# A recommendation tower: the layers of a pair moved into the next first half, the gram banks spread over the turns, and the first ids loaded in parts

### What does this kernel compute?

```python
e = stack([tbl_f[ids[:, f]] for f in range(26)], axis=1)       # (2048, 26, 128)
combined = concatenate([dense[:, None, :], e], axis=1)          # (2048, 27, 128)
interactions = einsum('bfd,bgd->bfg', combined, combined)[:, iu0, iu1]   # 351 a sample
h = concatenate([dense, interactions, dense], axis=1)           # (2048, 607)
h = maximum(h @ W_top1 + b_top1, 0)                             # 512
h = maximum(h @ W_top2 + b_top2, 0)                             # 256
y = h @ W_top3                                                  # (2048, 1), all float32
```

### What does the change do?

TensorE's list (`pair`). Layer 1, 2 and 3 of pair i - 2 now stand in pair i: layer 1 behind selections 1, 3 and 5 and the fifth turn, layer 2 behind selection 6 and behind the first half, layer 3 behind the first turn of the second half. The second half takes two gram banks behind each of the first four turns, where before it took four banks behind each of the first two. Pair 2 now stands outside the loop. VectorE's list follows. In the first pair the selections stand ahead of the turn of their step, three of them ahead of the first. The first ids come in three DMAs, of features 0 to 1, 2 to 4 and 5 to 7, the first ahead of the tables. The last tile's store and read back are issued half by SyncE and half by ScalarE.

```diff
 def selections(q, first, second):
-    n, early = NQ, 0 if first else EARLY if second else 1
-    if not (first or second):
+    if first:
+        starts = [0] + [FIRST + p * (SEL - FIRST) // (NQ - 1) for p in range(NQ)]
+        return range(starts[q], starts[q + 1])
+    n, early = NQ, EARLY if second else 1
+    if not second:
...
             sp.dma_start(index[:, :], ids).then_inc(s_index, 16)
+            load_first_ids(0)
...
-                if k == 0:
-                    load_ids_all(0, 0)
-                if k == 2:
+                if k < 2:
+                    load_first_ids(k + 1)
+                if k == 4:
                     load_ids_all(1, 1)
...
-            store(NP - 1, 1)
-            read_back(NP - 1, (1,))
+            store(NP - 1, 1, js=(0, 1))
+            read_back(NP - 1, (1,), chunks=(0, 1))
...
                 for q in range(NQ):
+                    if first:
+                        for k in selections(q, first, second):
+                            select(i, k, first, second)
                     turn(i, 0, q, first)
...
-                    for k in selections(q, first, second):
+                    if q == 4 and not (first or second):
+                        layer1(i - 2, 3)
+                    for k in selections(q, first, second) if not first else ():
                         select(i, k, first, second)
-
-                if second:
-                    pe.wait_ge(s_weights, 112)
-                    pe.wait_ge(s_wdense, 1)
-                    pe.wait_ge(s_dense, 32)
+                        if k in (1, 3, 5) and not second:
+                            layer1(i - 2, k // 2, first=third)
+                        if k == 6 and not second:
+                            layer2(i - 2, both, (0,))
+                if not (first or second):
+                    layer2(i - 2, both, (1,))
                 for q in range(NQ):
                     turn(i, 1, q, first)
-                    if q < 2:
-                        for b in range(4 * q, 4 * q + 4, 2):
-                            if not first:
-                                layer1(i - 1, b // 2, first=second)
-                            gram(i, 0, (b, b + 1))
+                    if last and q in (1, 2, 3):
+                        layer1(i - 1, q - 1)
+                    if q < NG // 2:
+                        gram(i, 0, (2 * q, 2 * q + 1))
...
-                    if q in (2, 3) and not (first or last):
-                        layer2(i - 1, both, (q - 2,))
-                    if q == NQ - 1 and not (first or last):
-                        layer3(i - 1, both)
-                    if q >= NQ - M2 and last:
-                        layer2(i - 1, both, (q - NQ + M2,))
+                    if q == 0 and not (first or second):
+                        layer3(i - 2, both)
+                    if last and q == 3:
+                        layer1(i - 1, 3)
+                        layer2(i - 1, both, (0,))
+                if last:
+                    layer2(i - 1, both, (1,))
...
+            act.wait_ge(s_prods, 2 * NP * NG)
+            store_quarter(act, 1, (2, 3))
+            act.wait_ge(s_stored[1], 64 * NP)
+            load_chunks(act, (1,), (2, 3))
...
+            make_onehot(0, 0, 0, first=True)
             for k in range(SEL):
                 split(k)
-                make_onehot(0, 0, k, first=True)
+                if k + 1 < SEL:
+                    make_onehot(0, 0, k + 1, first=True)
...
+            def pair(i, b, last=False):
+                own = slice(0, PAIR)
+                for k in range(RING, SEL + RING):
+                    if k < SEL:
+                        make_onehot(i, b, k)
+                    elif not last:
+                        make_onehot(i + 1, 1 - b, k - SEL)
+                    if k in (4, 6):
+                        relu1(i - 2, own, k // 2 - 2)
+                    if k == 7:
+                        relu1(i - 2, own, 2)
+                        relu1(i - 2, own, 3)
+                    if k in (8, 9):
+                        relu2(i - 2, own, k - 8)
+                result(i - 2, 2 * (i - 2), own)
```

More of the change, by code:

```diff
@@ L44 @@
 EARLY = 2
+FIRST = 3
+PARTS = (0, 2, 5, SEL)
 NGATHER = F - SEL
@@ L151, in program @@
         s_ids_all = [sem(f"s_ids_all{b}") for b in range(2)]
+        s_first_ids = [sem(f"s_first_ids{n}") for n in range(len(PARTS) - 2)] + [s_ids_all[0]]
         s_onehot = sem("s_onehot")
@@ L167, in program, with store_quarter, load_chunks @@
         s_passed = sem("s_passed")
+        def store_quarter(queue, a, js):
+            for j in js:
+                dst = square.rearrange("(f g) s -> f g s", g=F)
+                lo = a * T + j * GS
+                queue.dma_start(dst[:, :, lo:lo + GS], prods[a][C * j:C * j + C, F * j:F * j + F, :])\
+                     .then_inc(s_stored[a], 16)
+        def load_chunks(queue, tiles, chunks):
+            at, n = tiles[0] * T, len(tiles) * T
+            for c in chunks:
+                done = s_last[min(c, NCH - 1)] if tiles == (1,) else s_pairs
+                k = min(RPC, C - 1 - c * RPC)
+                if c < NCH:
+                    src = bass.AP(square.tensor, C * RPC * c * PAIR + at,
+                                  [[C * PAIR, k], [PAIR, HALF], [1, n]])
+                    queue.dma_start(pairs[0:k * HALF, c, at:at + n], src).then_inc(done, 16)
+                else:
+                    src = bass.AP(square.tensor, HALF * PAIR + at, [[PAIR, HALF], [1, n]])
+                    queue.dma_start(pairs[KP - HALF:KP, NCH - 1, at:at + n], src).then_inc(done, 16)
         block = ctx.enter_context(nc.Block())
@@ L176, in load_ids_all, with load_first_ids @@
                 sp.dma_start(ids_all[b].rearrange("p k s -> p (k s)"), src).then_inc(s_ids_all[b], 16)
+            def load_first_ids(n):
+                ks = slice(PARTS[n], PARTS[n + 1])
+                src = ids_t[0:1, ks.start * PAIR:ks.stop * PAIR].to_broadcast([128, (ks.stop - ks.start) * PAIR])
+                sp.dma_start(ids_all[0][:, ks, :].rearrange("p k s -> p (k s)"), src)\
+                  .then_inc(s_first_ids[n], 16)
             def load_weights():
@@ L201, in _, with store @@
                     sp.dma_start(dense[:, 0:PAIR], x_t[:, 0:PAIR]).then_inc(s_dense, 16)
-            def store(i, a, first=False):
+            def store(i, a, first=False, js=range(4)):
                 sp.wait_ge(s_prods, (2 * i + a + 1) * NG)
@@ L209, in store, with read_back @@
                     sp.wait_ge(s_pairs, 64 * i)
[L210 to L216, removed]
+                store_quarter(sp, a, js)
+            def read_back(i, tiles, first=False, chunks=range(NCH + 1)):
                 for a in tiles:
@@ L224, in read_back @@
                     sp.wait_ge(s_h1, M1 * i)
[L225 to L233, removed]
+                load_chunks(sp, tiles, chunks)
             def pair(i, b, first=False, second=False, last=False, late=False):
@@ L418, in _, with pair @@
             both = slice(0, PAIR)
-            def pair(i, first=False, second=False, last=False):
+            def pair(i, first=False, second=False, third=False, last=False):
                 if second:
@@ L456, in _ @@
             pair(1, second=True)
-            with pe.Fori(2, NP - 1) as i:
+            pe.wait_ge(s_weights, 112)
+            pe.wait_ge(s_wdense, 1)
+            pe.wait_ge(s_dense, 32)
+            pair(2, third=True)
+            with pe.Fori(3, NP - 1) as i:
                 pair(i)
@@ L533, in pair @@
                 for q in range(NQ):
+                    if first:
+                        for k in selections(q, first, second):
+                            if k + 2 < SEL:
+                                high_bits(k + 2)
+                            keep_selected(i, k, first)
                     keep(i, 0, q, first)
@@ L541, in pair @@
                         keep_selected(i, 0)
-                    for k in selections(q, first, second):
-                        if first and k + 2 < SEL:
-                            high_bits(k + 2)
+                    for k in selections(q, first, second) if not first else ():
                         keep_selected(i, k, first)
@@ L548, in pair @@
                     keep(i, 1, q, first)
-                    if q < 2:
-                        keep_prods(i, 0, range(4 * q, 4 * q + 4), first=first)
+                    if q < NG // 2:
+                        keep_prods(i, 0, (2 * q, 2 * q + 1), first=first)
             for k in range(2):
@@ L580, in make_onehot @@
             def make_onehot(i, b, k, first=False):
-                if k == 0:
+                if first and k in PARTS:
+                    dve.wait_ge(s_first_ids[PARTS.index(k)], 16)
+                elif k == 0:
                     dve.wait_ge(s_ids_all[b], 16 * (i // 2 + 1) if isinstance(i, int) else 8 * (i - b) + 16)
@@ L586, in make_onehot @@
                     dve.wait_ge(s_sel, SEL * i + k - RING + 1)
-                elif k == 0 and not first:
```

(25 more changed lines are left out.)

### Where does the old version spend its time?

The page is one execution under the profiler, slowest core; times in us unless marked ns, Lnnn a source line. Parts: engine busy times, 40 slices in busy tenths (PEclk is TensorE's granted clock), DMA queues, the critical chain, the costliest instruction groups (busy, mean ns, idle before and its releaser), DMA issues.

```text
span 538.9 us, 7469 instructions
## 1 busy us (share of the span) xinstructions
PE 402.7 (75%) x2832; PEld 374.3 (69%) x2832; DVE 184.7 (34%) x146; ACT 192.0 (36%) x361; POOL 275.6 (51%) x294
## 2 busy tenths in 40 slices
PE   0750329568696879959895989679894969689997
PEld 0640229557485879859885879579784959689997
DVE  3970216105042352234243344216223414326102
ACT  1430115334242524334341535145432524345440
POOL 6777734646546555656555655755564635600000
PEclk9965559968799879969897899869996979969999
DMA  8852201842115231513224221513151411302021
GB/s 261 244 175 54 55 26 34 238 100 71 40 36 148 50 83 33 144 46 81 56 56 127 62 74 39 153 37 90 39 147 41 81 40 39 67 16 48 1 50 33
DMA packets 62821, 43.30 MB, mean 80 GB/s; under 512 B 51508, under 2 KB 55435, under 8 KB 61778
## 3 DMA queue, kind: packets, MB, share of 16 engines
q1 hardware_dynamic: 53586, 24.16, 17.6%
q0 software_dynamic: 9216, 18.89, 13.1%
HBM read 37.27 MB, written 5.76 MB: 80 GB/s over the span
## 4 chain that ended last, share of the span: by engine, by line
PE 59%; another core or an unknown queue 22%; issue 8%; ACT 6%; DMA 3%; SPq 1%; DVE 1%; ACTq 0%
PE p_gram L344 21%; PE p_sel L324 19%; PE p_mlp L365 7%; PE p_turn L305 5%; PE p_mlp L402 3%; PE p_mlp L359 2%; DMA prods<-in_table 2%; ACT feats L487 2%; ACT feats L508 2%; ACT prods L523 1%; ACT high L492 1%; DMA square<-prods 1%; PE p_mlp L414 0%; DMA pairs<-square 0%
## 5 line engine op out<-in xcount | busy, mean ns | idle before, releaser
L277 POOL DMA_INDIRECT rows<-in_table,index x288 | 275.0, 955 | 195.8 <-issue 77.5
L594 DVE TENSOR_TENSOR onehot<-ids_all,p_rows 128x2048 fp32r<-128x2048 int32 x64 | 145.0, 2283 | 158.8 <-remote 75.9
L324 PE MATMUL p_sel<-onehot,high 125*128 125x256 f32 x512 | 143.9, 313 | 61.0 <-ACT feats L508 38.6
L324 PEld LDWEIGHTS p_sel<-onehot,high 125*128 125x128 f32 x512 | 109.4, 214 | 61.2 <-issue 61.1
L324 PE MATMUL p_sel<-onehot,low 125*128 125x256 f32 x512 | 140.1, 305 | 13.9 <-issue 13.9
L344 PE MATMUL p_gram<-feats 128*108 128x104 f32 x1024 | 126.5, 284 | 28.0 <-issue 14.9
L344 PEld LDWEIGHTS p_gram<-feats 128*108 128x108 f32 x1024 | 120.9, 197 | 37.7 <-issue 21.6
L324 PEld LDWEIGHTS p_sel<-onehot,low 125*128 125x128 f32 x512 | 109.7, 214 | 18.8 <-issue 18.8
L487 ACT ACTIVATE feats<-p_turn 128x512 f32<-128x512 f32 (+1 forms) x80 | 83.1, 1047 | 85.2 <-remote 61.1
L523 ACT ACTIVATE prods<-p_gram 108x416 f32<-108x416 f32 x128 | 65.4, 518 | 109.5 <-PE p_gram L344 71.8
L508 ACT ACTIVATE feats<-p_sel 128x128 f32<-128x128 f32 x128 | 40.7, 439 | 122.5 <-remote 74.8
(11 more groups left out here) (29 smaller groups left out, 81.0 us busy)
## 6 DMA issues: line engine op xcount, KB each, us to landing
ids_all<-in_ids_t SPq DMA_DIRECT2D x8, 1024.0 KB
square<-prods SPq DMA_DIRECT2D x64, 87.8 KB
rows<-in_table,index POOLq DMA_INDIRECT x288
prods<-in_table SPq DMA_DIRECT2D x8, 448.0 KB
pairs<-square SPq DMA_DIRECT2D x14, 117.0 KB
dense<-in_x_t SPq DMA_DIRECT2D x1, 896.0 KB
pairs<-square SPq DMA_DIRECT2D x7, 104.0 KB
wpairs<-in_w_pairs SPq DMA_DIRECT2D x1, 702.0 KB
```

The lines of the kernel that those rows point to most:

```text
L277: pool.indirect_dma_start(out=rows[a][:, f, :], out_offset=None, in_=tables[f], in_offset=bass.IndirectOffsetOnAxis(ap=index[:, (2 * i + a ...
L324: mm = pe.matmul(p_sel[k % 2][:, 0:PAIR], part[k][0:VP, c, :], hot, start=(c == 0 and part is high), stop=(c == VC - 1 and part is low))
L594: nc.vector.tensor_tensor(onehot[k % RING][:, :, :], at, of, ALU.is_equal).then_inc(s_onehot, 1)
```

### What were the times without the change?

| what | before |
|---|---|
| median of 3 runs | 538.69 us (531.59 to 541.02) |
| time of the profiled execution | 540.67 us |
| span of the profiled execution | 538.9 us |
| TensorE matmul busy | 402.7 us (75%) |
| GpSimd busy | 275.6 us (51%) |
| ScalarE busy | 192.0 us (36%) |
| VectorE busy | 184.7 us (34%) |
| mean granted TensorE clock | 0.86 |

### Did it help?

Change in run time: +6.4%.

The changed kernel takes 568.89 us (median of 10 runs, 566.34 to 574.38) against 540.75 us before in the same sessions (10 runs, 531.59 to 552.60): a ratio of 1.0639, 95% interval 1.0573 to 1.0705. It is slower by 6%. The ratio compares the means of the executions within 1.5% of the fastest of their kernel, 535.4 and 569.7 us; six of the ten of before lie above that, and so does its profiled one.

What follows compares the result with a forecast made beforehand. The prediction took TensorE to bound the kernel from the third pair on: 538.7 - 11 (layer 1 in waits) + 3 (alternation) - 2.5 (end queues) - 3 (start-up) = 525 us, range 512 to 539 us.

Steps and rivals of the forecast that it cites:

- the slow issue inside a selection comes near the load of the next ids, and stays: In each pair's selections: TensorE's slow issue, 1.83 us before one matmul, near the next ids' load, was expected to stay.
- Layer 1 between the selections fills ScalarE's waits, 11 us off: Behind the start-up: layer 1 fills most of about 14 us of TensorE's waits for ScalarE's selection copies, 11 us off.
- Alternation costs 3 us for ScalarE: Second half: alternating turns and gram banks adds new waits on ScalarE, half a microsecond a pair, 3 us in six pairs.
- The layers delay the gathers' buffers, 542 us at worst: Rival: layers among selections delay gathers' buffers and read back, ScalarE binds second halves by 3 us a pair; slower had 0.07.
- 3 us from the start-up: Start-up: the first one-hot begins earlier, though TensorE's slow issue sets the pace afterwards; 3 us off.
- 2.5 us from two queues at the end: Kernel's end: two queues halve the issue of the four stores (3.24 us) and of the read back, 2.5 us off.

### Why was the prediction wrong?

I forecast 525 us, faster, with 0.07 for slower. It came out at 568.9 us.

**The main cause.** Long unbroken runs of GpSimd's indirect gathers hold back TensorE: its matmuls are recorded on time and complete late, in the changed kernel's loop by up to about 10 us (a gram bank recorded to 344.9 us raised its semaphore at 354.71 us). I call such a stretch, in which TensorE's signals stay away, a hole. The change takes the layers out of the second half, so that the turns there come 2 to 4 us apart in place of 7. Each turn frees the rows of four gathers, which take 5.0 us to issue; the backlog joins into runs of 12 and 10 gathers a pair, where the kernel before had one run of 10. With the gathers left out behind the first pair, both kernels take the same time, 415.8 us before and 415.3 us changed, and no signal of TensorE behind the gathers is more than 0.02 us late; with all gathers they take 540.8 and 568.9 us. So the loss is in what the gathers cost: 13.6 us a pair before and 21.0 us changed, in pairs 3 to 6. With the layers put back between the turns in the order of before, so that the turns stand 7 us apart again, and all the rest as changed, the loss fell from 6.4% to 2.7% and a pair of the loop from 65 to 67 us to 57 to 61 us. That gathers are the cause is shown by leaving them out; that it is the length of their runs fits every reordering, but no run changed that length alone.

**The larger step that failed: "the slow issue inside a selection comes near the load of the next ids, and stays".** In each pair of the kernel before TensorE issues slowly for a while inside a selection (1.83 us ahead of one matmul). I put this down to the load of the next ids, the wrong neighbour, and its change at nothing. In the last pair of the kernel before there is no such load, and TensorE still paused 3.56 us at 468 us, in a run of 9 gathers; and in the changed kernel the first hole (341 to 355 us) has no DMA traffic but the gathers. Instruction fetches aren't it either: in the changed kernel's trace the queue for instructions moves one packet of 8 KB between 293 and 498 us, with several holes in those four pairs. It is the cost of the gathers, and it didn't stay: it grew from 13.6 to 21.0 us a pair, with two holes in place of one.

**"Layer 1 between the selections fills ScalarE's waits, 11 us off": the other step that failed.** I took the waits of selections for ScalarE's copies (38.6 us) for time that other matmuls could fill, and those of the loop for waits of about 1.20 us. The loop had only four, of 0.85, 1.20, 3.70 and 4.81 us. Without the later gathers of the kernel before only 1.7 us of the 38.6 is left. A late signal of an earlier matmul delays the copy, and the trace names the copy. A matmul put into such a gap waits in the same queue; I take it that this is why it gains nothing. Without gathers a pair of the loop takes 44.1 us before and 44.6 us changed: there were no 11 us to win.

**"Alternation costs 3 us for ScalarE."** The size fits: without gathers the loop's pairs are slower by 0.5 us each, though that is the whole change and not the alternation alone. With gathers the alternation is not what hurts: with the gram banks back in fours and all else as changed, the kernel took 585.7 us.

**"The layers delay the gathers' buffers, 542 us at worst."** The rival to my forecast asked only whether GpSimd's rows come too late, and whether ScalarE binds the second half. No turn of the loop waited for its rows, and without gathers ScalarE bound nothing (44.6 us a pair for 44.1). It is the gathers coming early and close that costs.

**"3 us from the start-up."** Nothing stayed of it: the second pair (pair 1, counted from 0) starts at 115.3 us after and 115.5 before, though the first selection began 5.4 us earlier (10.6 for 16.0 us). Without the later gathers the second pair starts at 83.1 us changed and 91.2 before, so the gathers took this gain too; GpSimd's longest runs of all stand there, 22 gathers changed and 36 before. Pair 3 starts 9.2 us earlier, but one pair's layers less are done by then; the last pair pays 7.0 us back.

**"2.5 us from two queues at the end."** The part from the end of the last gram's copy to the start of the last copy of y took 14.0 us before and 14.3 after. The stores' issue fell from 2.4 us on the chain to 1.7, their landing grew from 3.2 to 4.0. The chain of the changed kernel there (start us, us, what):

```profile
551.96 1.69 ACTq L180
553.65 0.04 issue
553.69 3.99 DMA square<-prods
557.67 0.02 issue
557.69 0.02 SPq L252
557.71 0.05 issue
557.75 2.66 DMA pairs<-square
```

### What carries over to other kernels?

Before filling a wait, check what the waited-for engine was itself waiting for: if an idle engine starts its copy long after the record of the matmul ends, the gap isn't a scheduling gap. An engine off the critical path that is fed by others' progress can change its pattern when the order changes; write down what its work will look like in time (here, turns 7 us or 2 to 4 us apart against 5.0 us of gathers). And the cheapest way to know whether a background stream costs anything is to leave it out: two such runs settled here what four schedules could not.

### What did the runs show of the hardware?

- 252 indirect gathers, whose DMA share is under 0.2 and whose rows no turn waited for, cost 122 us of 538 us of a kernel that TensorE bounds.
- In a long run TensorE's signals come far apart: the four transposes of a turn, 0.6 us elsewhere, took from 345.78 to 350.71 us in the loop and from 53.0 to 62.8 us in the first pair (kernel before; they are recorded to 31.8 us, so their signal came 31 us late, in a run of 36 gathers), and a bank of eight matmuls, 0.8 us elsewhere, from 344.80 to 349.74 us (changed kernel). A signal was 0.7 us late 3.5 us into one run and another still on time 4.7 us into the next. In the changed kernel the hold ended 2.4 to 2.5 us after the end of the last gather's issue (354.7 us for 352.4, 370.2 us for 367.7).
- With gathers in the pair the clock also falls: 0.86 before and 0.835 changed, 0.96 without them. In the hole that starts at 341 us it is 1.00 until 347.6 us and 0.5 from there to 361.2 us. The Trainium skill's page "TensorE: Matmul & The Clock Gate" (section "What's actually happening") says that inactivity lowers the clock; the trace agrees, as the clock falls behind the start of that hole and so follows from it.
- The Trainium skill's page "SBUF — State Buffer", section "Who interferes with whom", says that a DMA never contends with a compute engine. Leaving the gathers out made the kernel faster by 122 us. The two need not clash: no run here separates the gathers' traffic from GpSimd's work in issuing them, and that stays open. Gathers of the same bytes issued from another queue would tell; it wasn't tried.
